# Gathering 24 edge tiles' rows from the input instead of the computed table, and moving a small DRAM round trip to another queue

## The chip, the cores and the metric

One NeuronCore of a Trainium2 chip runs the kernel. The metric is the device time of one execution in microseconds (us). In the times below a gather is an indirect DMA that GpSimd issues: it reads one row of 160 floats from DRAM for each of 128 indices.

## What is computed

The layer is a graph convolution with a layernorm ahead of it. There are 3,125 nodes with 160 features each (64 scalars and 32 vectors of three components) and 53,125 edges, sorted by their destination node. Cut to what matters:

```python
h = relu(layernorm(x))                                  # (3125, 160)
xs, xv = h_s @ W1_s / 8, einsum('nmc,mk->nkc', h_v, W1_v) / sqrt(32)   # the "table"
w = silu(edge_embed @ fc_w1 + fc_b1) @ fc_w2 + fc_b2    # 192 weights for each edge
# for each edge: table row of its source node, times w and the edge's 4 harmonics
msg = [w_ss*xs[src]*sh0, w_vv*<xv[src],sh1>, w_sv*xs[src]*sh1, w_vs*xv[src]*sh0]
agg = segment_sum(msg, dst, 3125) / sqrt(0.5)
out_s, out_v = agg_s @ W2_s + h_s @ Wsc_s, agg_v @ W2_v + h_v @ Wsc_v   # scaled
out = x + h + [silu(out_s[:, :64]), out_v * silu(out_s[:, 64:])]
```

The table row of a node depends on that node's row of x alone.

## The kernel before

It has two stages, each a block in which every engine runs its own list of instructions, with a meeting of all engines at the end.

**Node stage** (lines 160 to 372). SyncE (SP) loads x as 25 tiles of 125 nodes in five groups (L165), then the indices and harmonics (L166 to L169), sends zeros over part of the accumulator `agg` (L173) and loads the other weights (L176). VectorE (DVE) makes the layernorm statistics of each tile (`tile_stats` L268, `mean_and_variance` L273), ScalarE (ACT) takes the root (`std` L242), DVE normalises (`normalised` L286). TensorE (PE) transposes each tile (L360, L361); ACT applies the relu and copies it to `hT` (`h_columns` L229); PE multiplies by the weights, two products per tile (L370, L371); ACT copies the result to `prod` (`products` L234), and SP stores it to the DRAM tensor `table` in five parts (L180). GpSimd (POOL) makes the identity, some constants and a block of zeros (L184 to L195); then it waits for the edge minima, which DVE works out in `minima` (L289), and sends them through DRAM (L197 to L203), so that `windows` (L311) on DVE gets them in another layout; at its end POOL clears a part of `agg` (L207). ACT clears another part (L237).

**Pass** (lines 425 to 776). The 416 edge tiles of 128 edges run in 104 quads of four; four quads make one iteration, 26 of them. Each quad q uses slot u = q mod 4. POOL issues the four gathers of a quad into `gath[:, u]` (L463); from the fifth quad on it first waits until DVE has used what that slot held (`p_prod`, L459). SP loads the edge embeddings. PE runs, for each step, `hidden(q)` (L682), `weights(q-1)` (L691, onto a bias that ACT copies in at L502), `scatter(q-2)` (L696 to L701), and once in an iteration, at u = 1, the output of a node tile (`node_tile`, L726 to L733). ACT applies the silu to the hidden layer (L496). DVE adds the quad q-2 to `agg` (`add_windows` L592, with the selection matrices of a later quad, L535 and L541, between), and then multiplies table rows by weights (`products`, L550 and L555). At u = 1, 2 and 3 it has a small step of the node tile (L604, L611, L617). The last quad is treated tile by tile (`last_products`).

The order in which the engines go on is set by semaphores: `p_hidps` (hidden layer in PSUM), `p_hid` (silu done), `p_w` (weights done), `p_prod` (products done), `p_out` (scatter done), `p_agg` (added). PE's `hidden(q)` waits for `p_hid` of the quad before, `scatter` for `p_prod` and for the `p_agg` of the quad before; DVE's `products` waits for the gathers to land and for `p_w`.

Of the kernel before, what the change touches and what calls it, by code (L numbers as in the profile page):

```python
# [7 lines left out]
ALU = mybir.AluOpType  # L8
# [25 lines left out]
ZEROS, ZERO_DMA, ZERO_POOL = 2048, 6144, 9300  # L34
WARM_NODES = 17
PC = 320
assert NI * SLOTS == NQ and NN * NTN == N and NG * G == NN and NI - LEAD == NN - 2

def build(nc, x, src_t, dst_t, dst_q, sh_t, emb_t, w1s, w1v, fc1, fb1, fc2, fb2, w2s, w2v, wscs, wscv, out):  # L40
    ctx = ExitStack()
    with ctx:
# [42 lines left out]
        ps = ctx.enter_context(nc.psum_tensor("ps", [128, 8, 512], F32))  # L85
        table = nc.dram_tensor("table", [N, D], F32, kind="Internal").ap()
# [15 lines left out]
        ident = sbt("ident", [128, 128])  # L102
        zero = sbt("zero", [128, 1])
        zeros = sbt("zeros", [128, ZEROS])
        eps = sbt("eps", [NTN, 1])
# [8 lines left out]
        w_tab = sbt("w_tab", [VD, 128])  # L114
# [11 lines left out]
        s_x = [sem(f"s_x{g}") for g in range(NG)]  # L126
        s_idx, s_dq, s_wn, s_wo, s_oz = (sem("s_" + n) for n in ("idx", "dq", "wn", "wo", "oz"))
# [32 lines left out]
        with nc.Block() as block:  # L160
            @block.sync
            def _(sp):
                for g in range(NG):
                    for lo, hi in ((0, WIDE), (WIDE, NTN)):
                        sp.dma_start(x_sb[lo:hi, g * G:g * G + G, :], xv[lo:hi, g * G:g * G + G, :]).then_inc(s_x[g], 16)  # L165
                sp.dma_start(dq[:, :, :], dst_q).then_inc(s_dq, 16)  # L166
                sp.dma_start(src_sb[:, :], src_t).then_inc(s_idx, 16)
# [9 lines left out]
                for t0, t1, pairs in stores:  # L177
# [5 lines left out]
            def _(pool):  # L183
# [12 lines left out]
                pool.wait_ge(s_mm, 1)  # L196
                nc.gpsimd.dma_start(dmin_d, dmin[:, :]).then_inc(s_mmout, 16)  # L197
                nc.gpsimd.dma_start(spread_d, spread[:, :]).then_inc(s_mmout, 16)
                pool.wait_ge(s_mmout, 32)
                flat = dmin_d.rearrange("q t -> (q t)").unsqueeze(0)  # L200
                nc.gpsimd.dma_start(minb[:, :], flat.broadcast_to([128, NT])).then_inc(s_mmb, 16)
                nc.gpsimd.dma_start(base[:, :], flat).then_inc(s_mmb, 16)
                nc.gpsimd.dma_start(spreadrow[:, :], spread_d.rearrange("q t -> (q t)").unsqueeze(0)).then_inc(  # L203
                    s_mmb, 16)
# [4 lines left out]
                pool.wait_ge(s_agg, 2)  # L209
# [3 lines left out]
            def _(act):  # L213
# [3 lines left out]
                nc.scalar.activation(root[:, :], eps[:, :], ACT.Sqrt)  # L217
# [21 lines left out]
                def std(g):  # L239
                    act.wait_ge(s_stat, g + 1)  # L240
                    sl = slice(g * G, g * G + G)
                    nc.scalar.activation(rstd[:, sl], meanvar[:, sl, 1], ACT.Sqrt, bias=eps[:, 0:1]).then_inc(s_std, 1)  # L242
# [10 lines left out]
                clear(ZERO_POOL, (N + WIN) * AC)  # L253
# [3 lines left out]
            def _(dve):  # L257
# [52 lines left out]

                def windows():  # L311
                    dve.wait_ge(s_idx, 48)
# [10 lines left out]
                nc.vector.memset(ps[64:96, 0:4, 0:2 * NTN], 0.0).then_inc(s_pz, 1)  # L323
# [22 lines left out]
                output_weights()  # L346
                windows()

# [28 lines left out]

        P = sb("P", [128, 2, QT, PC])
        aggT = sb("aggT", [128, AC, NTN])
# [9 lines left out]
            sem("p_" + n) for n in ("hidps", "hid", "w", "prod", "S", "out", "agg", "win"))  # L389
        p_prime, p_seed, p_M = (sem("p_" + n) for n in ("prime", "seed", "M"))  # L390
        n_cols, n_ps, n_act, n_xh, n_gate, n_res, n_out = (
            sem("n_" + n) for n in ("cols", "ps", "act", "xh", "gate", "res", "out"))
        pass_sems = p_emb + p_gath + p_last + [p_prime, p_seed, p_M, p_hidps, p_hid, p_w, p_prod, p_S, p_out, p_agg, p_win,
# [6 lines left out]
        hid_both = ps[:, 0:2, 0:TE]  # L400

# [23 lines left out]
        def passes():  # L425
            with nc.Block() as block:
# [27 lines left out]
                def _(pool):  # L454
                    pool.wait_ge(s_tabw, TABLE_IN)
                    for q in range(NQ):
# [3 lines left out]
                        for j in range(QT):  # L460
                            t = q * QT + j
                            landed = p_gath[u] if q < NQ - 1 else p_last[j]
# [5 lines left out]
                    for j in range(QT):  # L468
                        pool.wait_ge(p_last[j], 16)
# [351 lines left out]
```

## Time and profile before

| | |
|---|---|
| runs | 576.59, 581.98 and 582.00 us; median 581.98 us |
| the profiled execution | 576.59 us, of which 574.9 us from its first to its last instruction (the span) |
| TensorE clock granted, mean over the span | 0.699 of 2.4 GHz |
| PE busy with matmuls | 508.0 us (88% of the span) |
| DVE busy | 344.8 us (60%) |
| ACT busy | 185.3 us (32%) |
| POOL busy | 406.9 us (71%) |

### The profile page before, as it was taken

To read this page: it belongs to the slowest core of one execution; us is meant where nothing else is said; L and a number is where in the kernel's file an instruction comes from. 1 tells how busy PE (TensorE), PEld (TensorE's weight loads), DVE (VectorE), ACT (ScalarE), POOL (GpSimd) and SP (SyncE) were. 2 spreads that over 40 slices of the span, in tenths; PEclk is the share of its full clock that TensorE was granted. 3 is DMA by queue.
4 is the path that set the end of the run, shared out by engine and by line. 5 is a ranking of instruction groups with operands and counts; after the bars stand their busy time and mean duration, and the time that the engine had idled before them with its cause. 6 is when DMAs were issued, how large, how long until landed. Compare 5 with 4: busy or idle time off the path is not lost.

```text
span 574.9 us, 16769 instructions
## 1 busy us (share of the span) xinstructions
PE 508.0 (88%) x5900; PEld 439.4 (76%) x5900; DVE 344.8 (60%) x1126; ACT 185.3 (32%) x357; POOL 406.9 (71%) x434
## 2 busy tenths in 40 slices
PE   6857999999889999899798789879899879999876
PEld 6825888888778887678677768668788768887765
DVE  6825555565756547765655665566565756556854
ACT  3743213223423233422332241332232433124411
POOL 2257777777777777777777777777777777777770
PEclk9968555556975557965876786787655975557987
DMA  9932322232333232323323323322332332233231
GB/s 243 329 100 72 73 70 69 72 77 70 75 78 78 63 81 74 75 70 75 80 63 75 75 65 78 76 72 72 76 80 64 80 76 74 69 75 72 72 77 30
DMA packets 38784, 48.10 MB, mean 84 GB/s; under 512 B 9909, under 2 KB 31444, under 8 KB 38380
## 3 DMA queue, kind: packets, MB, share of 16 engines
q0 software_dynamic: 20160, 34.33, 24.8%
q1 hardware_dynamic: 18193, 13.46, 8.0%
q8 instruction: 10, 0.16, 0.1%
q10 hardware_dynamic: 410, 0.07, 0.1%
q14 instruction: 11, 0.08, 0.0%
HBM read 40.67 MB, written 4.00 MB: 78 GB/s over the span
## 4 chain that ended last, share of the span: by engine, by line
POOL 56%; issue 19%; PE 16%; DVE 2%; DMA 1%; DVEq 0%; POOLq 0%; ACT 0%
POOL gath L463 56%; PE ps L701 6%; PE ps L691 4%; PE ps L696 2%; PE ps L682 2%; DMA gath<-table,src_sb 1%; PE ps L733 1%; PE ps L697 1%; DVE P L555 1%; DVE agg L592 0%; PE ps L726 0%; PE ps L731 0%; PE ps L727 0%; DVE P L550 0%; DVE M L535 0%
## 5 line engine op out<-in xcount | busy, mean ns | idle before, releaser
L463 POOL DMA_INDIRECT gath<-table,src_sb x416 | 398.2, 957 | 128.7 <-issue 128.4
L701 PE MATMUL ps<-S,P 128*64 128x32 f32 x2496 | 234.8, 264 | 0.0
L701 PEld LDWEIGHTS ps<-S,P 128*64 128x64 f32 x2496 | 221.9, 188 | 0.0
L696 PE MATMUL ps<-S,P 128*64 128x48 f32 x832 | 156.9, 287 | 48.5 <-DVE agg L592 48.1
L696 PEld LDWEIGHTS ps<-S,P 128*64 128x64 f32 x832 | 106.2, 179 | 86.5 <-DVE agg L592 68.0
L550 DVE TENSOR_TENSOR P<-ps,gath 128x512 f32<-128x512 f32 x103 | 71.1, 690 | 145.8 <-DMA gath<-table,src_sb 73.4
L691 PE MATMUL ps<-fc_sb,hid 64*128 64x192 f32 x832 | 134.5, 459 | 0.1
L697 PE MATMUL ps<-S,P 128*64 128x16 f32 x832 | 130.6, 236 | 0.0
L496 ACT ACTIVATE hid<-ps,fb_sb 128x256 f32<-128x256 f32 x104 | 49.2, 473 | 215.9 <-PE ps L682 215.6
L697 PEld LDWEIGHTS ps<-S,P 128*64 128x64 f32 x832 | 115.3, 190 | 0.0
L592 DVE TENSOR_TENSOR agg<-ps,agg 128x64 f32 x412 | 91.3, 222 | 28.5 <-DVE agg L592 1.0
L691 PEld LDWEIGHTS ps<-fc_sb,hid 64*128 64x128 f32 x832 | 92.6, 255 | 18.1 <-issue 12.1
L555 DVE TENSOR_TENSOR P<-ps,gath 128x384 f32<-128x384 f32 x206 | 104.2, 548 | 0.0
L502 ACT COPY ps<-fb_sb 128x768 f32<-128x768 f32 x104 | 83.4, 802 | 9.1 <-DVE P L555 9.1
L682 PE MATMUL ps<-emb,fc_sb 16*128 16x128 f32 x416 | 67.5, 412 | 0.0
L682 PEld LDWEIGHTS ps<-emb,fc_sb 16*128 16x128 f32 x416 | 42.0, 246 | 8.1 <-issue 2.8
L488 ACT ACTIVATE gates<-ps 125x32 f32<-125x32 f32 x25 | 4.9, 197 | 131.9 <-PE ps L733 131.9
L535 DVE TENSOR_TENSOR M<-iota,dstrel 128x64 f32<-128x64 f32 x104 | 23.1, 222 | 35.2 <-PE ps L701 33.7
L541 DVE TENSOR_TENSOR S<-M,sh_sb 128x256 f32<-128x256 f32 x104 | 44.1, 424 | 0.1
L478 ACT COPY aggT<-agg 128x500 f32 (+1 forms) x24 | 26.7, 1111 | 10.9 <-DVE agg L592 10.9
L733 PEld LDWEIGHTS ps<-wo_v,aggT 96*125 96x125 f32 x144 | 28.7, 290 | 0.0
L733 PE MATMUL ps<-wo_v,aggT 96*125 96x32 f32 x144 | 28.5, 348 | 0.0
(90 smaller groups left out, 255.1 us busy)
## 6 DMA issues: line engine op xcount, KB each, us to landing
gath<-table,src_sb POOLq DMA_INDIRECT x416, 3.1
agg<-zeros SPq DMA_DIRECT2D x3, 1024.0 KB, 12.5
emb<-emb_t SPq DMA_DIRECT2D x104, 24.0 KB
out<-res SPq DMA_DIRECT2D x24, 78.1 KB
x_sb<-x SPq DMA_DIRECT2D x5, 350.0 KB
table<-prod SPq DMA_DIRECT2D x3, 420.0 KB
sh_sb<-sh_t SPq DMA_DIRECT2D x1, 840.0 KB, 8.0
table<-prod SPq DMA_DIRECT2D x1, 280.0 KB
```

What stands on the lines that cost most here:

```text
L463: nc.gpsimd.indirect_dma_start(gath[:, u, j, :], None, table, bass.IndirectOffsetOnAxis(ap=src_sb[:, t:t + 1], axis=0)).then_inc(landed, 16)
L496: nc.scalar.activation(hid[:, u % 2, :, :], hid_both, ACT.Silu, bias=fb1_sb[:, 0:1]).then_inc(p_hid, 1)
L502: nc.scalar.copy(w_ps(u)[:, :, 0:WN], fb2_sb[:, :].unsqueeze(1).broadcast_to([128, QT, WN])).then_inc(p_seed, 1)
L550: nc.vector.tensor_tensor(pu[:, :, 0:128].rearrange("p j (a m) -> p j a m", a=2), w[:, :, 0:128].rearrange("p j (a m) -> p j a m", a=2), g ...
L555: ins = nc.vector.tensor_tensor(pu[:, :, 128:PC].rearrange("p j (c a m) -> p j c a m", c=NC, a=2)[:, :, :, a, :], w[:, :, lo:lo + V0].unsq ...
L592: nc.vector.tensor_tensor(a, out_ps(q)[:, j, :, :].rearrange("p n c -> p (n c)"), a, ALU.add).then_inc(p_agg, 1)
L682: ins = nc.tensor.matmul(hid_ps(g), fc1_sb[r, :], emb[r, u, :], start=True, stop=True)
L691: ins = nc.tensor.matmul(w_ps(u)[:, 2 * h + g, 0:WN], hid[r, u % 2, g, :], fc2_sb[r, :], start=False, stop=True, skip_group_check=True)
L696: nc.tensor.matmul(oj[0:64, :, 0:3], pj[:, 64:128], sj[:, :, 1:4], start=True, stop=True)
L697: nc.tensor.matmul(oj[0:64, :, 3], pj[:, 0:64], sj[:, :, 0], start=True, stop=True)
L701: ins = nc.tensor.matmul(oj[64:128, :, c:4:3 - c], pj[:, lo:lo + 64], sj[:, :, 0:2 + c:1 + c], start=(c == 0), stop=(c == NC - 1), skip_gr ...
L733: ins = nc.tensor.matmul(o[:, 96 + V0 * k:96 + V0 * (k + 1)], sums[k][0:VD, :], wo_v[:, :], start=False, stop=(k == NC - 1), skip_group_ch ...
```

## The change

Of the four gathers of a quad at slot u = 3, the last one is left out of the pass from the third iteration on: 24 tiles. Their rows are fetched from `x` in the node stage instead, by 24 gathers on POOL into a new buffer `raw`, as soon as the indices have landed; that load now stands first on SP's queue. DVE and ACT make the layernorm statistics of these rows in four groups of six tiles, three of them in the node stage and the last in the first two iterations of the pass. In each iteration from the third on, one of the 24 tiles is turned into table rows: DVE normalises it and applies the relu (`raw_rows`, at u = 2 of the iteration before), PE transposes it within `hidden` at u = 1, ACT copies that out, PE multiplies it by the weights within `hidden` at u = 2, and ACT copies the result to the place in `gath` where the gather would have put it.

The minima's trip through DRAM moves from POOL to SP, between the first and the second of the table's stores. The part of `agg` that POOL cleared is cleared by ACT. The `ident`, `w_tab` and `eps` buffers live on into the pass.

```diff
-ZEROS, ZERO_DMA, ZERO_POOL = 2048, 6144, 9300
+ZEROS, ZERO_DMA = 2048, 6144
+RAW_FROM = 2
+NR = NI - RAW_FROM
+RG = 6
...
             def _(sp):
+                sp.dma_start(src_sb[:, :], src_t).then_inc(s_src, 16)
                 for g in range(NG):
...
-                sp.dma_start(src_sb[:, :], src_t).then_inc(s_idx, 16)
...
-                for t0, t1, pairs in stores:
+                for k, (t0, t1, pairs) in enumerate(stores):
+                    if k == 1:
+                        sp.wait_ge(s_mm, 1)
+                        sp.dma_start(dmin_d, dmin[:, :]).then_inc(s_mmout, 16)
+                        sp.dma_start(spread_d, spread[:, :]).then_inc(s_mmout, 16)
+                        sp.wait_ge(s_mmout, 32)
+                        flat = dmin_d.rearrange("q t -> (q t)").unsqueeze(0)
+                        sp.dma_start(minb[:, :], flat.broadcast_to([128, NT])).then_inc(s_mmb, 16)
+                        sp.dma_start(base[:, :], flat).then_inc(s_mmb, 16)
...
-                pool.wait_ge(s_mm, 1)
-                nc.gpsimd.dma_start(dmin_d, dmin[:, :]).then_inc(s_mmout, 16)
...
-                pool.wait_ge(s_spread, 1)
-                nc.gpsimd.memset(agg[:, ZERO_DMA:ZERO_POOL], 0.0).then_inc(s_agg, 1)
+                pool.wait_ge(s_src, 16)
+                for r in range(NR):
+                    t = (RAW_FROM + r) * SLOTS * QT + SLOTS * QT - 1
+                    nc.gpsimd.indirect_dma_start(
+                        raw[:, r, :], None, x,
+                        bass.IndirectOffsetOnAxis(ap=src_sb[:, t:t + 1], axis=0)).then_inc(s_raw[r // RG], 16)
...
-                clear(ZERO_POOL, (N + WIN) * AC)
+                clear(ZERO_DMA, (N + WIN) * AC)
+                for g in range(NR // RG - 1):
+                    raw_std(g)
...
+                def raw_moments(g):
+                    dve.wait_ge(s_raw[g], 16 * RG)
+                    for r in range(g * RG, g * RG + RG):
+                        nc.vector.bn_stats(raw_stats[:, r, :], raw[:, r, :]).then_inc(s_rstat, 1)
+                    dve.wait_ge(s_rstat, g * RG + RG)
+                    for r in range(g * RG, g * RG + RG):
+                        ins = nc.vector.bn_aggr(raw_mv[:, r, :], raw_stats[:, r, :])
+                    ins.then_inc(s_rmv, 1)
+                def raw_scale(g):
+                    dve.wait_ge(s_rstd2, g + 1)
+                    nc.vector.reciprocal(raw_rstd[:, sl], raw_rstd[:, sl])
+                    nc.vector.tensor_copy(raw_mean[:, sl], raw_mv[:, sl, 0]).then_inc(s_rinv, 1)
...
                 output_weights()
+                raw_moments(0)
                 windows()
+                for g in range(1, NR // RG - 1):
+                    raw_moments(g)
+                for g in range(NR // RG - 1):
+                    raw_scale(g)
...
-                        for j in range(QT):
+                        raw_tile = u == SLOTS - 1 and q // SLOTS >= RAW_FROM
+                        for j in range(QT - raw_tile):
...
+                        if with_raw and u == 1:
+                            ins = nc.scalar.copy(hrT[:, :, :], rawT_ps)
+                        if with_raw and u == 2:
+                            act.wait_ge(p_prod, q - 2)
+                            ins = nc.scalar.copy(gath[:, SLOTS - 1, QT - 1, :], raw_ps)
+                        ins.then_inc(p_hid, 1)
...
+                    def raw_rows(i):
+                        r = i - RAW_FROM
+                        nc.vector.tensor_tensor(hr[:, :], raw_flat[:, bass.ds(r * D, D)],
+                                                raw_mean[:, bass.ds(r, 1)].broadcast_to([128, D]),
+                                                ALU.subtract).then_inc(p_rsub, 1)
+                        dve.wait_ge(p_rsub, r + 1 + RG)
+                        nc.vector.scalar_tensor_tensor(hr[:, :], hr[:, :], 0.0,
+                                                       raw_rstd[:, bass.ds(r, 1)].broadcast_to([128, D]),
+                                                       ALU.max, ALU.mult).then_inc(p_rh, 1)
...
                     def hidden(i, q, u):
+                        if with_raw and u == 1:
+                            pe.wait_ge(p_rh, i - RAW_FROM + 1)
...
+                        if with_raw and u == 1:
+                            nc.tensor.transpose(rawT_ps[0:S0, 0, :], hr[:, 0:S0], ident[:, :])
+                            ins = nc.tensor.transpose(rawT_ps[:, 1, :], hr[:, S0:D], ident[:, :])
+                        if with_raw and u == 2:
+                            nc.tensor.matmul(raw_ps[:, 0:S0], hrT[0:S0, 0, :], w_s[0:S0, 0:S0], start=True, stop=True)
+                            ins = nc.tensor.matmul(raw_ps[:, S0:D], hrT[:, 1, :], w_tab[:, 0:VD], start=True, stop=True)
                         ins.then_inc(p_hidps, 1)
```

The last group's statistics, `last_raw_moments` and `last_raw_scale` on DVE and `last_raw_std` on ACT, are the same instructions for six tiles, run after the first quad, at the start of the second iteration and at the end of the first iteration.

## Rows read from the trace of the kernel before

**Rows 1.** The page's part 4: the chain that ended last, by engine.

```profile
POOL 56%; issue 19%; PE 16%; DVE 2%; DMA 1%; DVEq 0%; POOLq 0%; ACT 0%
```

**Rows 2.** Line L463: ns min/median/max, what ended POOL's idle time, landing.

```profile
L463 POOL DMA_INDIRECT gath<-table,src_sb x416: 942/946/1192, 37.3 to 561.0; - x139
...
  issue: 128.4, 415
...
DMA to landing us min/median/max: 2.6/3.1/3.8
```

**Rows 3.** Timeline of POOL: start us, us, engine, line, operation, idle before.

```profile
1.93 1.79 POOL L195 MEMSET zeros<- 128x2048 f32 x1
...
32.26 2.72 POOL L207 MEMSET agg<- 128x3156 f32 x1 [5.65 <-DVE widest_i L318]
...
37.29 1.02 POOL L463 DMA_INDIRECT gath<-table,src_sb  x1 [2.30 <-issue]
...
223.66 0.95 POOL L463 DMA_INDIRECT gath<-table,src_sb  x1 [0.30 <-issue]
...
561.01 0.95 POOL L463 DMA_INDIRECT gath<-table,src_sb  x1 [0.30 <-issue]
```

**Rows 4.** Stretches: length; busy us (count) PE PEld DVE ACT POOL; PEclk; DMA.

```profile
40.00:560.00 520.00, 471.35 (x5602) 406.86 (x5604) 313.14 (x984) 162.61 (x300) 394.49 (x413) 0.68 0.30 73
...
70.00:140.00 70.00, 70.00 (x697) 60.42 (x696) 39.08 (x124) 18.60 (x34) 53.24 (x56) 0.50 0.30 72
...
225.00:240.00 15.00, 12.98 (x231) 11.19 (x229) 11.62 (x38) 6.58 (x13) 11.34 (x13) 1.00 0.32 77
...
250.00:255.00 5.00, 4.55 (x49) 3.75 (x46) 3.13 (x10) 1.17 (x2) 3.78 (x4) 0.50 0.26 66
```

**Rows 5.** Timeline of PE, 100 to 109 us, granted clock 0.50.

```profile
100.36 0.80 PE L682 MATMUL ps<-emb,fc_sb 16*128 16x128 f32 x4
...
105.38 0.73 PE L726 MATMUL ps<-w_s,hTt 96*125 96x96 f32 x2
...
108.03 0.80 PE L682 MATMUL ps<-emb,fc_sb 16*128 16x128 f32 x4
```

**Rows 6.** Timeline of DVE, 215 to 240 us, first product of quads.

```profile
215.25 0.69 DVE L550 TENSOR_TENSOR P<-ps,gath 128x512 f32<-128x512 f32 x1 [3.29 <-PE ps L691]
...
224.24 0.68 DVE L550 TENSOR_TENSOR P<-ps,gath 128x512 f32<-128x512 f32 x1
...
227.83 0.69 DVE L550 TENSOR_TENSOR P<-ps,gath 128x512 f32<-128x512 f32 x1
...
240.03 0.69 DVE L550 TENSOR_TENSOR P<-ps,gath 128x512 f32<-128x512 f32 x1 [0.87 <-DMA gath<-table,src_sb]
```

**Rows 7.** Timeline of PE in the node stage, granted clock 1.00.

```profile
10.91 0.27 PE L360 MATMUL ps<-ident,z_sb 125*64 125x125 f32 x1
...
11.57 0.27 PE L360 MATMUL ps<-ident,z_sb 125*64 125x125 f32 x1
```

**Rows 8.** Timeline of DVE in the node stage.

```profile
19.95 0.44 DVE L273 BATCH_NORM_AGGREGATE meanvar<-stats 125x2 f32<-125x6 f32 x5
...
20.30 1.20 DVE L268 BATCH_NORM_STATS2 stats<-x_sb 125x6 f32<-125x160 f32 x5
...
27.48 0.42 DVE L309 TENSOR_SCALAR wo_s<-wo_s 96x96 f32<-96x96 f32 x2
...
30.53 0.59 DVE L314 SCALAR_TENSOR_TENSOR dstrel<-dst_sb,minb 128x416 f32<-128x416 int32 x1 [2.63 <-DMA spreadrow<-spread_d]
```

**Rows 9.** Groups by line: count, busy us, mean ns of one.

```profile
L604 DVE SCALAR_TENSOR_TENSOR xh<-z_sb,x_sb 125x160 f32 x21 | 6.6, 315 | 0.0
...
L286 DVE TENSOR_SCALAR z_sb<-x_sb,rstd,nmr 125x160 f32<-125x160 f32 x25 | 7.3, 358 | 0.2
...
L237 ACT COPY agg<-zero 128x3264 f32<-128x3264 f32 x1 | 2.9, 2913 | 0.0
...
L496 ACT ACT_TABLE_LOAD x1 | 1.3, 1283 | 3.5 <-PEq L160 3.5
```

More of the change, by code:

```diff
@@ L126, in build @@
         s_x = [sem(f"s_x{g}") for g in range(NG)]
+        s_raw = [sem(f"s_raw{g}") for g in range(NR // RG)]
+        s_src, s_rstat, s_rmv, s_rstd2, s_rinv = (sem("s_" + n) for n in ("src", "rstat", "rmv", "rstd2", "rinv"))
         s_idx, s_dq, s_wn, s_wo, s_oz = (sem("s_" + n) for n in ("idx", "dq", "wn", "wo", "oz"))
@@ L216, in _ @@
                 act.wait_ge(s_zero, 2)
-                nc.scalar.activation(root[:, :], eps[:, :], ACT.Sqrt)
+                nc.scalar.activation(root[:, :], eps[0:NTN, :], ACT.Sqrt)
                 act.wait_ge(s_own, 2)
@@ L400, in build, with landed @@
         hid_both = ps[:, 0:2, 0:TE]
+        rawT_ps = ps[0:VD, 0:2, TE:2 * TE]
+        raw_ps = ps[:, 1, 2 * TE:2 * TE + D]
+        def landed(i, u):
+            whole = (i + 1) * (16 * QT)
+            if u < SLOTS - 1 or isinstance(i, int) and i < RAW_FROM:
+                return whole
+            return i * (16 * QT - 16) + 16 * (QT + RAW_FROM - 1)
         def w_ps(u):
@@ L495, in step @@
                             act.wait_ge(p_w, q - 1)
-                        nc.scalar.activation(hid[:, u % 2, :, :], hid_both, ACT.Silu, bias=fb1_sb[:, 0:1]).then_inc(p_hid, 1)
+                        ins = nc.scalar.activation(hid[:, u % 2, :, :], hid_both, ACT.Silu, bias=fb1_sb[:, 0:1])
+                        with_raw = not (isinstance(i, int) and i < RAW_FROM)
+                        if with_raw and u == 1:
[4 more added lines that the diff above has]
+                        ins.then_inc(p_hid, 1)
                         if isinstance(i, int) and i == 0 and u < 2:
@@ L507, in step, with last_raw_std @@
                             node_tile(tile)
+                    def last_raw_std():
+                        g = NR // RG - 1
+                        act.wait_ge(p_rmv, 1)
+                        nc.scalar.activation(raw_rstd[:, g * RG:], raw_mv[:, g * RG:, 1], ACT.Sqrt,
+                                             bias=eps[:, 0:1]).then_inc(p_rstd, 1)
                     for i in range(LEAD + 1):
@@ L636, in step @@
                                 gated(tile)
+                        if u == 2 and not (isinstance(i, int) and (i < RAW_FROM - 1 or i == NI - 1)):
+                            if not (isinstance(i, int) and i < RAW_FROM):
+                                dve.wait_ge(p_hidps, q)
+                            raw_rows(i + 1)
+                        if tile is not None:
                             if u == 3:
```

76 lines of the change are left out of this document (55 added, 21 removed).

## Prediction

> **What bounds the kernel now.** Read the chain of waits first: POOL's gathers and the issue gaps between them are 75% of it, PE 16% [rows 1]. Then line L463: a gather takes 0.946 us at the median, the idle time ahead of it is put down to "issue" 415 times out of 416, and to nothing that another engine does for any length [rows 2]. So POOL runs without a pause. Its timeline gives the rate: from 37.29 to 561.01 us there are 415 intervals, 523.72/415 = 1.262 us a gather [rows 3]. An iteration of 16 gathers takes 16 x 1.262 = 20.2 us.
>
> Then ask how close the next engine is. PE's timeline at a granted clock of 0.50 (1.2 GHz) shows a plain step of 105.38 - 100.36 = 5.02 us and a node tile of 108.03 - 105.38 = 2.65 us [rows 5]. An iteration of four steps and one node tile is 4 x 5.02 + 2.65 = 22.7 us, longer than POOL's 20.2. At 1.00 (2.4 GHz) DVE's timeline shows four quads, among them a node tile, from 224.24 to 240.03, the last of them 0.87 us late for a gather: 15.79 - 0.87 = 14.9 us [rows 6]. So at the slow clock PE falls 2.5 us an iteration behind the gathers, and at the fast clock the quads win back 5.3. Between 40 and 560 us the mean granted clock is 0.68, so the share of slow time is (1 - 0.68)/0.5 = 0.64 [rows 4]. The four slots of `gath` carry the difference: even at the latest quad seen, product at 215.25 us and done some 1.75 us later, POOL came for that slot (its gather at 223.66, 0.30 after it was free) 6.4 us after it was released [rows 3, 6]; a quad that waits for its gather has some 12 us.
>
> **The change, part by part.** *Gathers leave the pass.* 24 x 1.262 = 30.3 us of POOL's uninterrupted stream. An iteration has 15 gathers, 18.9 us.
>
> *Gathers in the node stage.* POOL is free there from 1.93 + 1.79 = 3.7 us on [rows 3]. The index load now stands first on SP's queue, ahead of x; taking 4.2 us for its landing (the statistics of x follow it, so I shift DVE by 0.5 us), 24 gathers end at 4.2 + 30.3 = 34.5 us. The clearing that is taken off POOL ended at 32.26 + 2.72 = 35.0 [rows 3], so POOL costs nothing, if the gathers keep their pass rate beside the node stage's other work. The trace has no gather there; in the pass the longest took 1.192 us [rows 2], by which 24 would end 5.9 us later, at 40.4. The Trainium skill's page "SBUF — State Buffer", section "Who interferes with whom", says that a DVE tensor_scalar in its two-port mode and a GpSimd instruction shut each other out for a whole instruction, and names descriptor generation as what starves. The normalisation is 25 tensor_scalar operations, 7.3 us busy [rows 9]; if each held a gather up in full, POOL would end at 41.8 and the sum below would be some 4 us longer. No run here shows it yet; the pass rate is taken for the sum.
>
> *DVE's new tail.* Six statistics and six aggregations: 6/5 x 1.20 + 6/5 x 0.44 = 2.0 us, 2.1 with the wait between [rows 8]. In the old order DVE ends its weights at 27.9 and sits until 30.53 for the minima [rows 8], and `windows` is done at 32.26, when POOL is released [rows 3]. Now: 27.9 + 0.5 + one group 2.1 = 30.5; `windows` 1.7; two groups 4.2; three scalings of two tiny operations and their waits, 1.3 as an estimate from operations of 0.2 to 0.4 us there. It ends at 37.7. The engines meet 2.7 us later than at 35.0; I take 3. It is nothing if the groups overlap better, 7 if gathers or minima are late.
>
> *Minima on SP.* The trip now blocks SP between its first and second table store, and what is queued behind it are four stores of two DMAs. The old trip ended when the last of it had landed, 30.53 [rows 8]; taking the same length, delayed by an issue or two, DVE gets it at about 31.4, beside its group 0. The late stores are needed only by the pass's first gather, near 40. I cost it at nothing; if that cover is gone, it is the 1 to 3 us in the bound of 7.
>
> *ACT.* Its clearing doubles: 6420/3264 x 2.91 = 5.7 us [rows 9], from 30.1 to about 36; the three roots after it fall into DVE's tail. The last group's root in the pass wants another activation table, twice 1.28 us [rows 9], near 60 us, where the quad has some 12 us of room. Nothing.
>
> *PE's new work.* Two transposes and two products per raw tile. The node stage does the same set in 11.57 - 10.91 = 0.66 us at 1.00 [rows 7]; at 0.50 I double it, 1.32. A slow iteration becomes 22.7 + 1.3 = 24.0 us.
>
> *DVE's new work.* Two operations of 128 x 160 with two inputs, 0.315 us each [rows 9], and a wait between: 0.75 us an iteration. At the fast clock DVE and PE hand over to one another, so I add both: 14.9 + 0.66 + 0.75 = 16.3 us. ACT's two copies stand between a hidden layer and a wait that PE reaches later; nothing.
>
> *Who is late next.* Against POOL's 18.9 us an iteration, PE now loses 5.1 us per slow iteration and wins 2.6 per fast one. On average both keep up if the slow share s satisfies s/24.0 + (1 - s)/16.3 >= 1/18.9, that is s <= 0.43. Before, the same sum (22.7, 14.9, 20.2) gives 0.76 with 0.64 seen. So the change lives on whether the clock gives more fast time. The trace says it does when PE is behind: from 225 to 240 us, while quads were late, the clock stayed at 1.00 with PE 13.0 of 15 us busy, and it fell (0.50 from 250 to 255) only after DVE was waiting for gathers again, at 240.03 [rows 4, 6]. A larger lag lengthens a fast stretch. Against that stands a slow stretch of 70 us at 100% busy, 70 to 140 us [rows 4]: I cannot say what ends one. The slots take 12 - 1.3 = 10.7 us of lag (four slots of 15/16 the time), two slow iterations, 48 us. A stretch of 70 us overruns that by 22 us, 22 x 5.1/24 = 4.7 us of POOL standing still. I take 5 for the whole pass.
>
> **Sum.** On the profiled execution's 576.6 us (span 574.9 and 1.7 around it): 576.6 - 30.3 + 3 + 5 = 554. The median shown is 5.4 us above that execution; no trace shows why. The end of the pass stays as it is: its last quad loses one gather and keeps four products.
>
> **Rivals.** *(a) PE becomes the bound.* If the slow share stays 0.64, an iteration takes 1/(0.64/24.0 + 0.36/16.3) = 20.5 us, 0.3 more than POOL's 20.2 now: 24 x 0.3 + 3 = 10 us slower, 587. It decides from the share where an iteration reaches 20.2 - 3/24 = 20.1, at s = 0.59. For it speaks the 70 us stretch; against it that fast stretches ended only without a lag. With the slow clock throughout it would be 24 x 3.8 + 3 = 94 us slower, 671.
>
> *(b) Part of the gain.* A slow share between 0.43 and 0.59 gives everything from 554 to 577; at 0.52, 19.6 us an iteration, 24 x 0.7 = 17 us of the 30 are lost, 566.
>
> *(c) No stall at all.* If a busy PE gets the fast clock soon, the 5 us go: 549. The Trainium skill, "TensorE: Matmul & The Clock Gate", section "What's actually happening", has the clock throttled by default and released by activity, which would make this the outcome. The 70 us at full busy and 0.50 [rows 4] do not agree, so it is not the likeliest.
>
> *(d) The node stage eats more.* Gathers at 1.5 us apiece, or minima late: 558. It is inside the first case's range.
>
> **How the numbers follow.** The forecast with (c) and (d), 546 to 562: 0.61. (b), 562 to 576: 0.18. (a), and what lies on its near side: 0.21. Under 1%, about 6 us, a measurement of this kernel can't tell a change from none. Faster by over 1%: 0.61 and most of (b), 0.74; within 1%, 0.10; slower, 0.16. The time is 554; its own range 546 (no stall, no later start) to 562; for 8 in 10, 546 to 580.
>
> **What would show it.** Gathers in the pass at 1.262 us with POOL idle only on issue, and a first gather near 40 us: the POOL steps hold. POOL idle put down to DVE's products: (a) or (b), and the share of 0.50 in the clock tells which. An iteration of 24.0 us in a stretch at 0.50 and of 16.3 at 1.00 while late: the terms for PE and DVE hold. Node-stage gathers longer than 1.26 us beside the normalisation: (d). The prediction is wrong if fast stretches end while quads are still late, or if slow ones of over 50 us stay as frequent.

## The result: 5.5% slower, with TensorE as the new bound

The changed kernel takes 626.55 us at the median, the kernel before 577.45 us, which is 8.5% between the medians. The ratio of 1.055, with a 95% interval of 1.049 to 1.061, compares only the executions within 1.5% of each kernel's quickest, and the profiled execution of the changed kernel, 631.47 us, is not among them. Single executions of the changed kernel lie between 607.62 and 673.93 us, far wider apart than those of the kernel before (574.88 to 582.00). The profiled execution took 54.9 us more than that of before.

Busy time by engine and the chain that ended last (the page's parts 1 and 4), kernel after:

```profile
PE 576.2 (91%) x6044; PEld 490.6 (78%) x6044; DVE 371.9 (59%) x1230; ACT 201.9 (32%) x411; POOL 398.8 (63%) x428
...
PE 74%; DVE 7%; issue 5%; POOL 4%; DVEq 2%; DMA 0%; POOLq 0%; ACT 0%
```

The chain has turned over: before, POOL's gathers and issue gaps were 75% and PE 16% [rows 1]; now PE is 74% and POOL 4%. The line of the gathers (L526, before L463) and that of DVE's products (L629, before L550) say the same, in the view of one line; the last three lines are those of the kernel before:

```profile
L526 POOL DMA_INDIRECT gath<-table,src_sb x392: 940/946/1150, 46.6 to 595.5; - x196
  issue: 115.1, 335
  DVE P L634: 74.6, 57
...
L629 DVE TENSOR_TENSOR P<-ps,gath x103: 680/692/693, 55.1 to 609.2; 128x512 f32<-128x512 f32 x103
  PE ps L818: 126.4, 69
  DMA gath<-table,src_sb: 9.5, 7
...
L550 DVE TENSOR_TENSOR P<-ps,gath x103: 680/692/693, 45.7 to 558.6; 128x512 f32<-128x512 f32 x103
  DMA gath<-table,src_sb: 73.4, 45
  PE ps L691: 72.4, 41
```

A gather still takes 0.946 us, as in [rows 2], but POOL now stands still for 74.6 us until DVE's products free a slot. Those products wait for PE's weights (L818), hardly for gathers any more; before, they waited for each about as long.

The added 54.9 us can be read off these lines and the spans. The pass's first gather is at 46.6 instead of 37.3 us [rows 3]: 9.3. The first products follow 8.5 us later, as before (45.7 - 37.3 = 8.4): 0.1. The products run from 55.1 to 609.2 us, 554.1 us, where the same line of before, L550, ran from 45.7 to 558.6, 512.9 us: 41.2. After the last of them the kernel needs 629.8 - 609.2 = 20.6 us instead of 574.9 - 558.6 = 16.3: 4.3. Three quarters of the loss is therefore the rate of the pass: 102 intervals of a quad in 554.1 us are 21.7 us per iteration, against 20.1.

Stretches of the kernel after (start and end, length; busy us and count of PE, weight loads, DVE, ACT, POOL; granted clock; DMA share; GB/s):

```profile
40.00:610.00 570.00, 536.38 (x5726) 453.12 (x5727) 338.55 (x1082) 177.40 (x354) 373.07 (x392) 0.63 0.27 66
190.00:197.00 7.00, 7.00 (x86) 6.01 (x84) 5.25 (x15) 2.58 (x4) 5.46 (x6) 0.50 0.29 70
197.00:204.00 7.00, 6.78 (x90) 5.78 (x90) 4.68 (x17) 1.90 (x6) 4.76 (x6) 0.98 0.34 84
204.00:230.00 26.00, 26.00 (x242) 21.95 (x242) 13.52 (x42) 8.06 (x17) 16.23 (x17) 0.50 0.26 64
```

The mean clock fell from 0.68 [rows 4] to 0.63, though PE was busier. The three short stretches show how: at 197 us the clock rises, at 204 it falls again after 7 us, with PE busy for 6.78 of them, and it stays at 0.50 for 26 us in which PE has no gap at all. PE was behind throughout: DVE's first product of a quad waited for PE's weights just before that fast stretch and just after it.

```profile
195.47 0.69 DVE L629 TENSOR_TENSOR P<-ps,gath 128x512 f32<-128x512 f32 x1 [0.58 <-PE ps L818]
...
205.16 0.69 DVE L629 TENSOR_TENSOR P<-ps,gath 128x512 f32<-128x512 f32 x1 [2.16 <-PE ps L818]
```

From 99 us on no product of that line waits for a gather, so every later fast stretch ended while quads were late. In windows of 1 us those stretches are 3 to 13 us long, where those in the pass of the kernel before are 10 to 31.

What PE ran as the clock fell is in its timeline (start, us, line, output from inputs): the node tile, the hidden layer, the two new products (L808, L809), and the weights, the first of which already run partly at 0.50 (1.31 us for eight, where eight at 1.00 took 0.92 at 198.47):

```profile
198.47 0.92 PE L818 MATMUL ps<-fc_sb,hid 64*128 64x192 f32 x8
...
201.14 0.46 PE L853 MATMUL ps<-w_s,hTt 96*125 96x96 f32 x2
...
202.56 0.49 PE L803 MATMUL ps<-emb,fc_sb 16*128 16x128 f32 x4
202.99 0.43 PE L808 MATMUL ps<-w_s,hrT 64*128 64x64 f32 x2
203.35 0.46 PE L809 MATMUL ps<-w_tab,hrT 96*128 96x96 f32 x2
203.74 1.31 PE L818 MATMUL ps<-fc_sb,hid 64*128 64x192 f32 x8
```

### The profile page after: what moved, and what is told of

Same layout as the page of the kernel before. It is cut to its first block, busy times and chain, and to the rows that moved or that the text cites. A ratio compares the mean times of both kernels' runs of the same rounds, so it can differ in the third digit from the quotient of the medians.

```text
span 629.8 us, 17341 instructions
## 1 busy us (share of the span) xinstructions
PE 576.2 (91%) x6044; PEld 490.6 (78%) x6044; DVE 371.9 (59%) x1230; ACT 201.9 (32%) x411; POOL 398.8 (63%) x428
## 4 chain that ended last, share of the span: by engine, by line
PE 74%; DVE 7%; issue 5%; POOL 4%; DVEq 2%; DMA 0%; POOLq 0%; ACT 0%
PE ps L828 24%; PE ps L818 17%; PE ps L823 8%; PE ps L803 7%; POOL gath L526 4%; PE ps L860 4%; PE ps L824 3%; DVE agg L672 3%; PE ps L853 2%; PE ps L809 2%; PE ps L808 2%; DVE P L634 2%; PE ps L858 1%; PE ps L854 1%; PE ps L805 1%
## 5 line engine op out<-in xcount | busy, mean ns | idle before, releaser
L526 POOL DMA_INDIRECT gath<-table,src_sb x392 | 373.1, 952 | 189.7 <-issue 115.1
L828 PE MATMUL ps<-S,P 128*64 128x32 f32 x2496 | 256.9, 277 | 0.0
L828 PEld LDWEIGHTS ps<-S,P 128*64 128x64 f32 x2496 | 243.7, 203 | 0.0
L823 PE MATMUL ps<-S,P 128*64 128x48 f32 x832 | 170.5, 303 | 27.5 <-DVE agg L672 27.1
L823 PEld LDWEIGHTS ps<-S,P 128*64 128x64 f32 x832 | 115.0, 194 | 68.4 <-issue 35.3
L629 DVE TENSOR_TENSOR P<-ps,gath 128x512 f32<-128x512 f32 x103 | 71.1, 691 | 136.5 <-PE ps L818 126.4
L818 PE MATMUL ps<-fc_sb,hid 64*128 64x192 f32 x832 | 147.2, 495 | 0.1
L824 PE MATMUL ps<-S,P 128*64 128x16 f32 x832 | 140.4, 249 | 0.0
L824 PEld LDWEIGHTS ps<-S,P 128*64 128x64 f32 x832 | 127.2, 209 | 0.0
L818 PEld LDWEIGHTS ps<-fc_sb,hid 64*128 64x128 f32 x832 | 101.0, 275 | 20.7 <-issue 16.7
L803 PE MATMUL ps<-emb,fc_sb 16*128 16x128 f32 x416 | 70.1, 426 | 0.0
L224 POOL DMA_INDIRECT raw<-x,src_sb x24 | 22.9, 952 | 7.2 <-issue 7.2
L860 PE MATMUL ps<-wo_v,aggT 96*125 96x32 f32 x144 | 25.5, 323 | 0.0
```

Source lines behind the costliest of these rows:

```text
L526: nc.gpsimd.indirect_dma_start(gath[:, u, j, :], None, table, bass.IndirectOffsetOnAxis(ap=src_sb[:, t:t + 1], axis=0)).then_inc(arrived, 16)
L629: nc.vector.tensor_tensor(pu[:, :, 0:128].rearrange("p j (a m) -> p j a m", a=2), w[:, :, 0:128].rearrange("p j (a m) -> p j a m", a=2), g ...
L803: ins = nc.tensor.matmul(hid_ps(g), fc1_sb[r, :], emb[r, u, :], start=True, stop=True)
L818: ins = nc.tensor.matmul(w_ps(u)[:, 2 * h + g, 0:WN], hid[r, u % 2, g, :], fc2_sb[r, :], start=False, stop=True, skip_group_check=True)
L823: nc.tensor.matmul(oj[0:64, :, 0:3], pj[:, 64:128], sj[:, :, 1:4], start=True, stop=True)
L824: nc.tensor.matmul(oj[0:64, :, 3], pj[:, 0:64], sj[:, :, 0], start=True, stop=True)
```

## The experiments

### First question: is it the rows that PE makes, and their place?

The theory after this reading: the two products of a raw tile stand right behind the node tile and the hidden layer, and PE loses its clock to them; without PE's new work the change keeps its gain. The rivals: the node stage or the gathers themselves cost the time; or it is only the place, just behind the node tile, which the expectations call theory C. Four kernels were made from the changed one.

**node_stage_only** keeps the new node stage and all 416 gathers of the pass; no rows are made from `raw`.

```diff
-                        raw_tile = u == SLOTS - 1 and q // SLOTS >= RAW_FROM
+                        raw_tile = 0
...
-                        with_raw = not (isinstance(i, int) and i < RAW_FROM)
+                        with_raw = False
```

> The changed node stage alone: the 24 rows are still fetched and their statistics made, the minima's trip is on SP, but the pass fetches all 416 tiles and makes no rows. In the changed kernel's trace the pass's first gather stands at 46.6 us against 37.3 before. Theory A (the start costs 9 us by itself): 577 + 9 = about 586, POOL without a pause in the pass. Rival (the late start is hidden by the slack of the pass): 577 to 580.

590.69 us (581.28 to 598.11), ratio to the kernel before 1.012, interval 1.005 to 1.019; granted clock from 100 to 500 us 0.65. The first gather of the pass is at 45.2 us, and POOL waits for DVE's products for 6.7 us, so it does not run quite without a pause. The node stage by itself costs about what the later start does, 8 us, about a fifth of the loss. The clock of 0.65 stands here without any row work, at the 0.65 of the changed kernel; it comes back in the third question.

**rows_and_all_gathers** makes the rows but keeps the 24 gathers; ACT copies the rows to a buffer that nobody reads.

```diff
-                        raw_tile = u == SLOTS - 1 and q // SLOTS >= RAW_FROM
+                        raw_tile = 0
...
-                            ins = nc.scalar.copy(gath[:, SLOTS - 1, QT - 1, :], raw_ps)
+                            ins = nc.scalar.copy(junk[:, :], raw_ps)
```

> The changed kernel, but the 24 gathers stay in the pass too and the rows that are made go to a buffer that nobody reads. Theory B (PE's work and its clock set the pass, POOL's 30 us are worth nothing): the same as the changed kernel, 607 to 670. Rival (POOL's gathers still count, the rows' work adds to them): 30 us over the changed kernel, 640 and more.

623.12 us (611.66 to 634.17), within the changed kernel's spread, as theory B has it. Its stretch from 100 to 500 us and, from the view of waits, what POOL waited for (us, times, longest):

```profile
100.00:500.00 400.00, 382.12 (x3965) 325.51 (x3964) 230.07 (x722) 120.42 (x245) 276.45 (x290) 0.60 0.27 67
...
POOL gath L527 <- DVE P L635: 46.5, 34, 4.0
```

With 24 gathers more on POOL the time is the same: once PE is the bound, the 30 us that the change takes from POOL are worth nothing.

**fewer_gathers_only** drops the 24 gathers and makes no rows: PE, ACT and DVE do none of the row work in the pass but the last group's statistics, and those tiles use what an earlier gather left.

```diff
-                        with_raw = not (isinstance(i, int) and i < RAW_FROM)
+                        with_raw = False
...
-                                dve.wait_ge(p_hidps, q)
-                            raw_rows(i + 1)
+                                pass
+                            pass
```

> The changed kernel without the rows: the 24 gathers are left out of the pass and nothing stands in for them, so those tiles use what an earlier gather left. PE, DVE and ACT have the work of before in the pass. If the gathers bound the pass: 577 + 9 - 30 = 556. If the slow clock's share stays at 0.64 with 22.7 us an iteration at 0.50 and 14.9 at 1.00, an iteration takes 1/(0.64/22.7 + 0.36/14.9) = 19.1 us, 24 x 1.1 = 26 us less: 560. If PE's clock falls once the gathers are quicker: 577 or more.

567.81 us (552.86 to 579.12), ratio 0.976, interval 0.962 to 0.990. In its profiled execution (552.86 us):

```profile
100.00:500.00 400.00, 369.41 (x4561) 320.13 (x4560) 257.92 (x808) 132.72 (x247) 303.14 (x319) 0.70 0.30 75
...
POOL gath L526 <- DVE P L634: 2.4, 8, 0.3
```

The gain of the gathers exists: in that execution POOL runs through with 2.4 us of waiting and ends near the forecast. The slower executions have no trace; their clock over the span is lower (0.652 to 0.699, against 0.719), and the one at 0.652 takes 579.12 us, no less than the kernel before. From here to the changed kernel it is 59 us at the median, and only the row work lies between the two.

Without the row work the clock does what the prediction took it to do. In this trace PE is late from 174 us on, and the fast stretch that follows lasts until DVE waits for a gather again:

```profile
207.00:237.00 30.00, 24.98 (x424) 21.38 (x421) 23.05 (x74) 12.17 (x24) 22.85 (x24) 1.00 0.32 77
...
214.30 0.69 DVE L629 TENSOR_TENSOR P<-ps,gath 128x512 f32<-128x512 f32 x1 [1.03 <-PE ps L818]
...
229.74 0.69 DVE L629 TENSOR_TENSOR P<-ps,gath 128x512 f32<-128x512 f32 x1 [1.63 <-DMA gath<-table,src_sb]
```

So it is with the other fast stretches of this trace that lie before the end of the pass, and with those of node_stage_only and of the kernel before.

**products_u3** moves the two products and ACT's copy from u = 2 to u = 3, away from the node tile.

```diff
-                        if with_raw and u == 2:
+                        if with_raw and u == 3:
```

> The changed kernel with the two products of a raw tile, and ACT's copy of them, one step later (u = 3), away from the node tile. The amount of work is the same. Theory C (place: the fast clock ends where the node tile, the hidden layer and the raw products follow each other without a scatter): fast stretches of 10 us and more come back, a slow share near 0.64 or less, 570 to 600. Rival D (amount: PE has too much work at any clock share): the same as the changed kernel, 607 to 670, with fast stretches of some 7 us.

663.34 us (640.40 to 667.18), the median higher still:

```profile
100.00:500.00 400.00, 391.30 (x3784) 334.70 (x3783) 220.74 (x686) 114.95 (x234) 249.31 (x262) 0.54 0.25 61
```

Theory C falls: away from the node tile the clock is lower (0.54), not higher. Whether the place matters the other way is not shown, since all four times lie in the changed kernel's range. They are what rival D expected, so amount and clock have still to be told apart.

### Second question: PE's amount of work, or its clock?

Theory D: PE has too much to do, whatever the clock. Theory E: at a higher clock the same work fits, and the clock is what was lost. To tell them apart PE gets more work, not less. In **wide_hidden** the hidden layer's two products read 128 rows of weights and embeddings instead of 16, the added rows being zeros; the result is unchanged.

```diff
-        fc1_sb = sb("fc1_sb", [32 + 2 * NB, 2 * HID])
-        emb = sb("emb", [32 + 2 * NB, SLOTS, TE])
+        fc1_sb = sb("fc1_sb", [128, 2, 2 * HID])
+        emb = sb("emb", [128, SLOTS, TE])
...
-                            r = slice(32 * g, 32 * g + 2 * NB)
-                            ins = nc.tensor.matmul(hid_ps(g), fc1_sb[r, :], emb[r, u, :], start=True, stop=True)
+                            ins = nc.tensor.matmul(hid_ps(g), fc1_sb[:, g, :], emb[:, u, :], start=True, stop=True)
```

> The changed kernel, but the two products of the hidden layer read 128 rows instead of 16 each; the added rows of both operands are zero, so results, columns and the number of instructions stay. Theory E (the change is slower because TensorE spends more of the pass at 1.2 GHz; the rows' work itself would fit): if more rows at work lift the granted clock, it goes well over 0.63 in the pass, POOL runs without a pause again, 46.6 + 392 x 1.262 + some 14 after the last gather = 555 to 560. Rival D (PE's added work is too much at any clock): 605 and more, as the changed kernel, whatever the clock.

552.51 us (552.47 to 552.84), ratio 0.954, interval 0.950 to 0.959. This version computes the whole layer and beats both kernels. Its stretch, its gathers, and one hidden layer with the product behind it in PE's timeline:

```profile
100.00:500.00 400.00, 343.75 (x4758) 297.54 (x4758) 271.80 (x861) 145.29 (x294) 303.11 (x319) 0.89 0.30 74
...
L527 POOL DMA_INDIRECT gath<-table,src_sb x392: 942/946/1157, 44.6 to 536.3; - x196
  issue: 124.5, 376
  DVE P L635: 4.9, 16
...
303.42 0.69 PE L803 MATMUL ps<-emb,fc_sb 128*128 128x128 f32 x4
304.04 0.43 PE L808 MATMUL ps<-w_s,hrT 64*128 64x64 f32 x2
```

At the fast clock the wider hidden layer lasts 304.04 - 303.42 = 0.62 us to the next product, where the narrow one took 202.99 - 202.56 = 0.43. PE has more to do at the same clock, and yet the kernel is 74 us faster: theory D falls, theory E stands. The clock went from 0.65 in the same stretch of the changed kernel to 0.89, and POOL waits for 4.9 us in all, at 1.258 us a gather (491.7 us in 391 intervals). The changed kernel's own executions go the same way without any edit: 607.62 us at a clock of 0.679 over the span, 626.41 at 0.625, 673.93 at 0.579.

**wide_hidden_before** is the kernel before with the same widening, to see whether the widening is a gain of its own. The edit is that of wide_hidden.

> The kernel before with the same wide hidden products, as a control. Theory E: POOL bounds it at either clock, so 570 to 580 with a higher clock. If it gets faster by more than 2%, the kernel before was bound by the clock too, and the comparison with wide_hidden has to be made against this one.

575.68 us (573.81 to 581.31), ratio 0.998, interval 0.994 to 1.002:

```profile
100.00:500.00 400.00, 356.98 (x4390) 311.82 (x4387) 244.88 (x778) 127.77 (x239) 303.33 (x318) 0.75 0.29 74
```

The clock is high enough either way there, and POOL sets the time. The whole gain of wide_hidden comes from the change, once the clock allows it.

**wide_hidden_u3** puts the widening under products_u3, the worst kernel so far: if place has an effect of its own, some of the 37 us between the medians of products_u3 and the changed kernel should be left.

> products_u3 with the wide hidden products. Theory E: its 663 us were the clock alone (0.58), so it falls to the time of wide_hidden, within 5 us. Rival C (the place costs by itself, a wait on the way from the raw products to the quad's products at u = 3): 20 us and more over wide_hidden.

559.68 us (553.53 to 564.54), ratio 0.969, interval 0.962 to 0.976, clock 0.83. That is 7 us above wide_hidden, a little outside what the clock alone was to leave, and far from 37. At 0.83 the place costs little; what is left goes with a clock that is lower by 0.06, and whether the place lowers it is not shown.

### Third question: which part of PE's work takes the clock down?

**transposes_only** keeps DVE's two operations, the transposes and ACT's copy out; the products and the copy to `gath` are left out, and those tiles use an old gather.

```diff
-                        if with_raw and u == 2:
-                            nc.tensor.matmul(raw_ps[:, 0:S0], hrT[0:S0, 0, :], w_s[0:S0, 0:S0], start=True, stop=True)
-                            ins = nc.tensor.matmul(raw_ps[:, S0:D], hrT[:, 1, :], w_tab[:, 0:VD], start=True, stop=True)
```

> The changed kernel without the two products of a raw tile and without the copy of their result (those tiles use what an earlier gather left); the transposes and their copy stay. They cost PE 0.56 us of a slow iteration, the products 1.29. Theory G (the clock is lost to the products, which keep few rows at work between the node tile and the quad's weights): granted clock in the pass near the 0.71 of the kernel without any row work, 553 to 579. Rival D' (any added PE time costs in proportion, some 50 us for 1.85): 570 to 590.

575.16 us (568.90 to 586.57), ratio 0.988, interval 0.974 to 1.003:

```profile
100.00:500.00 400.00, 369.27 (x4402) 315.42 (x4400) 257.95 (x812) 133.70 (x260) 291.83 (x307) 0.69 0.29 72
...
233.03 0.69 DVE L625 TENSOR_TENSOR P<-ps,gath 128x512 f32<-128x512 f32 x1 [1.32 <-PE ps L811]
```

The time fits both theory G and rival D'; the clock of 0.69 is what G expected. The second line shows that here too a fast stretch can end while quads are late: the clock is 0.97 from 221 to 228 us and 0.50 from 228 to 242, and the product at 233 still waits for PE. But other fast stretches of this trace last 27 us, and the mean clock stays at 0.69.

**products_only** leaves the transposes and the copy of their result out; the products work on a constant.

```diff
-                        if with_raw and u == 1:
-                            nc.tensor.transpose(rawT_ps[0:S0, 0, :], hr[:, 0:S0], ident[:, :])
-                            ins = nc.tensor.transpose(rawT_ps[:, 1, :], hr[:, S0:D], ident[:, :])
```

> The changed kernel without the transposes and their copy; the products read a constant and their result is copied as before, so the rows are not the right ones. Theory G: 600 and more, granted clock in the pass 0.65 or less, as the changed kernel. Rival D': 590 to 605.

645.43 us (632.02 to 655.59):

```profile
100.00:500.00 400.00, 391.35 (x3924) 337.72 (x3920) 232.09 (x721) 117.06 (x229) 255.69 (x269) 0.56 0.26 63
```

Rival D' falls: it had 590 to 605. With no row work the clock of this stretch is 0.70 (fewer_gathers_only) or 0.65 (node_stage_only), with the transposes alone 0.69, with the products alone 0.56. Single stretches scatter, so here is the clock over the span of all executions: 0.633 to 0.723 in the kernel before, node_stage_only, fewer_gathers_only and transposes_only, and 0.572 to 0.617 in products_only. The products lower the clock, or ACT's copy of their result, which goes with them in both runs; no wait in these traces is put down to that copy. How the parts add up is open: the changed kernel, with products and transposes, lies higher than products_only (0.579 to 0.711, mean 0.642). Theory G had named the products, and gave as the reason that they read few rows (64 and 96). **wide_products** tests the reason: zeros to 128 rows, the rest as in the changed kernel.

```diff
-        w_s = sb("w_s", [VD, S0 + 96])
+        w_s = sb("w_s", [128, S0 + 96])
...
-        w_tab = sb("w_tab", [VD, 128])
+        hrT = sb("hrT", [128, 2, TE])
+        w_tab = sb("w_tab", [128, 128])
...
-                            nc.tensor.matmul(raw_ps[:, 0:S0], hrT[0:S0, 0, :], w_s[0:S0, 0:S0], start=True, stop=True)
+                            nc.tensor.matmul(raw_ps[:, 0:S0], hrT[:, 0, :], w_s[:, 0:S0], start=True, stop=True)
```

> The changed kernel with the two products of a raw tile reading 128 rows instead of 64 and 96, the added rows zero; the same columns, instructions and results. Theory G: the clock in the pass rises over 0.63 and the time falls under the changed kernel's 607 to 674, by an unknown part of the way to the 552 us of wide_hidden. Rival (the rows at work in these products do not matter, only the time they take): 607 to 674 with 0.63 or less.

645.71 us (640.53 to 661.40), ratio 1.111, interval 1.096 to 1.126:

```profile
100.00:500.00 400.00, 380.69 (x4001) 325.67 (x4000) 232.68 (x726) 121.94 (x247) 259.84 (x275) 0.61 0.26 64
```

No better than the changed kernel. The second half of G falls: the products lower the clock, but padding their few rows does not bring it back. What about them does it stays open.

### Fourth question: the late start

**wide_hidden_trip** is wide_hidden with the minima's trip back on POOL, after the 13th and the 17th of the node-stage gathers. Theory F: SP, blocked by the trip, delays the stores and with them the start.

```diff
-                    if k == 1:
-                        sp.wait_ge(s_mm, 1)
-                        sp.dma_start(dmin_d, dmin[:, :]).then_inc(s_mmout, 16)
...
+                    if r == 12:
+                        pool.wait_ge(s_mm, 1)
+                        nc.gpsimd.dma_start(dmin_d, dmin[:, :]).then_inc(s_mmout, 16)
```

> wide_hidden with the minima's trip back on POOL, after the 13th and the 17th gather of the node stage. Theory F (the start's 9 us are the blocked SP queue: 14 us between its first and second table store): first gather near 40 instead of 46.6, some 5 us under wide_hidden. Rival (the DMA engines are full until 40 us, the start is late anyway): the same as wide_hidden within 2 us.

552.88 us (551.13 to 557.55), ratio 0.954, interval 0.948 to 0.959; the first gather of the pass at 44.92 us, against 44.58 in wide_hidden. Theory F falls as it was put: with SP free of the trip, and its stores issued earlier, the start is no earlier. But the run moves the delay as well as removing it. The ends of DVE's and of POOL's lists in the node stage of wide_hidden_trip:

```profile
40.99 0.13 DVE L351 COPY raw_mean<-raw_mv 128x6 f32<-128x6 f32 x1
...
38.42 0.95 POOL L214 DMA_INDIRECT raw<-x,src_sb  x1 [0.30 <-issue]
```

DVE is done 1.7 us earlier than in wide_hidden (42.70 there), and POOL's last gather starts 5.05 us later (33.37 there), because the trip now stands among the gathers. What ended last in this run is not shown.

## Why the prediction was wrong, step by step

**The sum's largest term was right.** 24 gathers fewer are worth 30 us of POOL's stream where POOL is the bound: wide_hidden's gathers last 491.7 us, those of before 523.7 [rows 3], 32.0 less. That its 552.5 us lie so near the forecast of 554 is in part luck: its start was 7.3 us later than before, where the sum had 3, and its waits for DVE are no longer than an issue gap (0.3 us), where the sum had 5 us of standing still.

**The outcome was rival (a), at a rate that its own formula gives.** With the slow share that was measured, and its slow iteration as measured, the forecast's formula gives the rate of the pass. A slow iteration, in the timeline of DVE's first product of a quad (start, us, idle before it):

```profile
508.79 0.69 DVE L629 TENSOR_TENSOR P<-ps,gath 128x512 f32<-128x512 f32 x1 [4.58 <-PE ps L818]
...
533.37 0.69 DVE L629 TENSOR_TENSOR P<-ps,gath 128x512 f32<-128x512 f32 x1 [4.58 <-PE ps L818]
```

533.37 - 508.79 = 24.6 us, forecast 24.0. The slow share is (1 - 0.63)/0.5 = 0.74, and 1/(0.74/24.6 + 0.26/16.3) = 21.7 us per iteration: what the products took. No fast iteration while late can be read in the changed kernel, whose longest fast stretch is 13 us. In products_only one can, from 483.55 to 500.16 us at a clock of 1.00: 16.6 us without the transposes, so the 16.3 was somewhat low.

**The step that failed: "A larger lag lengthens a fast stretch", and the 5 us of standing still that rest on it.** The sum is only right if the slow share falls from 0.64 to 0.43. It rose to 0.74, and POOL stood still for 74.6 us instead of 5; after its last gather the kernel still needed 629.8 - 595.5 = 34.3 us, where before it needed 574.9 - 561.0 = 13.9. The 5 us were also taken from one slow stretch of 70 us for the whole pass. At an unchanged share the text's own rival (a) has 20.5 us an iteration, 1.6 more than POOL's 18.9, and 24 of those are 38 us.

The rule was read from one fast stretch of 15 us, which ended after the lag had [rows 4, 6]. Without the row work it holds: in the other fast stretches of that trace, in fewer_gathers_only and in node_stage_only. With the row work it does not: the first sign of failure that the text names came, fast stretches that end while quads are still late, as at 204 us. The second did not come: no slow stretch of the changed kernel's pass is longer than 45 us, where before one has 85 and two have 58. It is the fast stretches that became short. The prediction made the clock depend on the lag alone and did not ask what the new instructions would do to it.

Even where the rule held the share did not fall far enough: in fewer_gathers_only it is (1 - 0.70)/0.5 = 0.60. A lag there lengthens a fast stretch but does not begin one, as a stretch of node_stage_only shows in which DVE's first product of every quad waits for PE:

```profile
320.00:446.00 126.00, 126.00 (x1236) 109.28 (x1235) 71.17 (x218) 36.12 (x67) 92.53 (x98) 0.50 0.29 70
```

At the old share of 0.64 the formula gives 1/(0.64/24.6 + 0.36/16.3) = 20.8 us an iteration, already more than POOL's 20.2 before. So the loss has two parts, a clock that did not rise as the sum needed and a clock that fell with the products. That a higher clock would have kept the gain is shown by wide_hidden: more work for PE, clock 0.89, 552.5 us. Why the products act on the clock is not shown; their few rows (wide_products) do not explain it, and a place away from the node tile (products_u3) did not bring it back.

**The Trainium skill's rule on the clock.** The rival (c) drew on the Trainium skill, "TensorE: Matmul & The Clock Gate", section "What's actually happening": throttled by default, released by activity. By that rule the busiest PE should have had the fast clock; the trace of after does not agree in the stretch from 204 to 230 us, 26.00 of 26 us busy at 0.50.

**PE's new work was mis-sized.** 1.32 us was taken for a slow iteration, twice the node stage's set at 1.00 [rows 7]. In the slow stretch of the changed kernel (PE's timeline):

```profile
505.73 0.68 PE L808 MATMUL ps<-w_s,hrT 64*128 64x64 f32 x2
506.35 0.74 PE L809 MATMUL ps<-w_tab,hrT 96*128 96x96 f32 x2
507.02 1.65 PE L818 MATMUL ps<-fc_sb,hid 64*128 64x192 f32 x8
...
522.08 0.42 PE L805 MATMUL ps<-ident,hr 128*64 128x128 f32 x1
522.64 1.65 PE L818 MATMUL ps<-fc_sb,hid 64*128 64x192 f32 x8
```

The products take 507.02 - 505.73 = 1.29 us and the transposes 522.64 - 522.08 = 0.56, together 1.85. That is 0.5 us more than the term, about the 0.6 by which the iteration was longer than forecast.

**DVE's and ACT's work held.** DVE's two operations take 0.32 us each, as forecast, and no wait in the pass is put down to ACT's copies.

**The gathers in the node stage held, the start did not.** POOL's timeline of after, the first and the last of the 24 and the pass's first:

```profile
3.90 1.10 POOL L224 DMA_INDIRECT raw<-x,src_sb  x1 [0.18 <-issue]
...
32.81 0.94 POOL L224 DMA_INDIRECT raw<-x,src_sb  x1 [0.30 <-issue]
...
46.59 0.95 POOL L526 DMA_INDIRECT gath<-table,src_sb  x1 [12.84 <-issue]
```

(32.81 - 3.90)/23 = 1.257 us a gather, the pass's rate, and an end at 33.8 us where 34.5 was forecast: rival (d)'s gathers of 1.5 us did not come. Nor did the lengthening beside the normalisation, which the Trainium skill's page "SBUF — State Buffer", section "Who interferes with whom", has for a DVE tensor_scalar in the two-port mode; whether these ran in that mode no row shows. Yet the pass starts 9.3 us later, where 3 was taken and 7 was the bound. What is late is DVE and SP, the other half of rival (d), late minima. SP's and DVE's timelines of after:

```profile
20.73 5.45 SPq L195 DMA_DIRECT2D dmin_d<-dmin  x1
...
35.98 5.34 SPq L205 DMA_DIRECT2D table<-prod  x8
...
38.65 0.59 DVE L355 SCALAR_TENSOR_TENSOR dstrel<-dst_sb,minb 128x416 f32<-128x416 int32 x1 [3.85 <-DMA spreadrow<-spread_d]
...
44.71 0.13 DVE L350 COPY raw_mean<-raw_mv 128x6 f32<-128x6 f32 x1
```

The issue of one small transfer holds SP for 5.45 us, and the minima that were to reach DVE at about 31.4 us reach it at 38.65. DVE's list ends at 44.84 us instead of the forecast's 37.7, and the pass's first gather follows 1.75 us later, as it does in wide_hidden (42.83 and 44.58). The forecast of 37.7 also holds a slip: it starts `windows` at 30.5, before its own 31.4 for the minima. The DMA engines are full meanwhile:

```profile
30.00:40.00 10.00, 2.36 (x22) 2.17 (x20) 3.95 (x19) 7.69 (x8) 2.84 (x4) 0.84 0.93 182
```

0.93 of their time from 30 to 40 us, where the same stretch of before has 0.29. The 24 gathers run beside the input loads, the stores and the zeros, and the sum had counted them on POOL alone. How much of this stretch is theirs is not shown, since the late stores (35.98 us on) lie in it too. Nor is the trip's place on SP shown to be the cause, since with the trip on POOL the pass starts no earlier (wide_hidden_trip).

## What to carry to other kernels

Where an engine off the critical path runs near its limit at one clock level and has room at the other, work that is moved to it must be judged by what it does to the clock, not only by its microseconds: here a change that saves 30 us of gathers and adds 1.85 us of PE's work to a slow iteration lost 49 us at the median. A cheap test for a lost clock is to give the engine more work that changes nothing, as with the zero rows of the hidden layer: if the clock rises and the kernel gets faster, the clock was it. If it does not, as in wide_products, nothing is shown. And transfers that are moved into a stage count against the DMA engines there, besides the queue that issues them.

## What the runs showed of the hardware

Reading 128 rows instead of 16 in one small pair of products, with zeros in the added ones, raised the mean granted clock from 0.65 to 0.89 under the change (wide_hidden), and the executions came within 0.4 us of one another (552.47 to 552.84). In the kernel before the same edit raised it from 0.68 to 0.75 (wide_hidden_before). The same padding of the two raw products left it at 0.61. Two products a raw tile, 24 times in the pass, with ACT's copy of their result, went with a clock of 0.56 (products_only), against 0.65 to 0.70 without them. A gather of the node stage landed 7.7 us after its issue at the median, where the pass of before had 3.1 [rows 2], in a stage whose DMA engines show 0.93 to 1.08 of their time busy from 10 to 40 us.
